# Value products in three parts a cycle of four key tiles, and scores partly one head at a time

### What is the reference?

```python
def _layernorm(x, axis=-1, eps=1e-05): ...
def _L0_xattn_ref(query, key, value, w_q, w_k, w_v, w_o, b_o):
    # NUM_HEADS = 16, D_K = 8
    Q = (query @ w_q.T).reshape(b, sq, NUM_HEADS, D_K).transpose(0, 2, 1, 3)
    K = (key @ w_k.T).reshape(b, sk, NUM_HEADS, D_K).transpose(0, 2, 1, 3)
    V = (value @ w_v.T).reshape(b, sk, NUM_HEADS, D_K).transpose(0, 2, 1, 3)
    scores = jnp.einsum('bhqd,bhkd->bhqk', Q, K) / math.sqrt(D_K)
    scores = scores + _alibi_bias(sq, sk, scores.dtype)[None]   # slope of the head * (k - q)
    attn = jax.nn.softmax(scores, axis=-1)
    ctx = jnp.einsum('bhqk,bhkd->bqhd', attn, V).reshape(b, sq, D_MODEL)
    return ctx @ w_o.T + b_o
# x (1, 1024, 128) float32, ctx_1024 (1, 6404, 128) float32
x = x + _L0_xattn_ref(_layernorm(x, axis=-1), ctx_1024, ctx_1024, ...)
x = x + _L0_ffn_ref(_layernorm(x, axis=-1), ...)   # top 3 of 64 experts, 128 -> 512 -> 128
```

### What does the change do?

- A unit's value products are cut at even distances into 38 parts (`PARTS`) of 348 or 352 columns in place of 52 of 256. A part that reaches over the edge of a burst has two pieces with their own matmuls (`part`).
- Four slots become a cycle with three places for products. The first product of a unit stands in the fifth place (`PART_LAG`), and of the 39 places of a unit one, the fourth after its change, is empty.
- The scores of tiles 4d and 4d+3 come in pairs, those of tiles 4d+1 and 4d+2 one head at a time, in the order `TURN`, with steps A or products between. The exponentials follow that order.
- Waits, the ring of banks, and the places of the copy, the fold and the transposes of maxima are fitted to the new order.

```diff
 SLOTS = 52
 EXPS = 2 * KT
 BURSTS = (KT + 1) // 2
-HALVES = 2 * BURSTS
+
+
+
+CYCLES = SLOTS // 4
+PLACES = 3
+PARTS = PLACES * CYCLES - 1
+PART_LAG = 4
 PRING = 5
 SBANKS = 3
-FOLD_AT = 8
+FOLD_CYCLE = 2
 CW = 512
 NCHUNK = (SKP + CW - 1) // CW
 
@@ -81,13 +87,29 @@
 
 
 
+TURN = ((0, 0), (0, 1), (1, 1), (1, 0), (2, 1), (2, 0), (3, 0), (3, 1))
+ORDER = [(4 * c + k, h) for c in range(CYCLES) for k, h in TURN if 4 * c + k < KT]
+TURN_OF = {kh: n for n, kh in enumerate(ORDER)}
+
+
+def exps_upto(kt):
+
+    return 1 + max(TURN_OF[k, h] for k in range(kt) for h in range(2))
+
+
+
+
+COPY_AFTER = 2, 0
+FOLD_TURN = TURN_OF[4 * FOLD_CYCLE, 1] + 1
+
 
 def ring_base(u):
-    return 1 + (2 * KT + 1) * min(u, 1) + (2 * KT + 2) * max(u - 1, 0)
+    return 1 + (EXPS + 1) * min(u, 1) + (EXPS + 2) * max(u - 1, 0)
 
 
 def ring_score(u, kt, h):
-    return ring_base(u) + 2 * kt + h + (1 if u and kt > FOLD_AT else 0)
+    n = TURN_OF[kt, h]
+    return ring_base(u) + n + (1 if u and n >= FOLD_TURN else 0)
 
 
 def ring_maxima(u):
@@ -95,17 +117,28 @@
 
 
 def ring_sums(u):
-    return ring_base(u + 1) + (2 * (FOLD_AT + 1) if u < NU - 1 else -1)
+    return ring_base(u + 1) + (FOLD_TURN if u < NU - 1 else -1)
 
 
 RING = {}
 for _u in range(NU):
     RING[ring_maxima(_u)] = "maxima", _u
     RING[ring_sums(_u)] = "sums", _u
-    for _kt in range(KT):
-        for _h in range(2):
-            RING[ring_score(_u, _kt, _h)] = "score", _u * EXPS + 2 * _kt + _h
+    for _kt, _h in ORDER:
+        RING[ring_score(_u, _kt, _h)] = "score", _u * EXPS + TURN_OF[_kt, _h]
 assert sorted(RING) == list(range(len(RING)))
+
+
+def part(n):
+
+    edges = [round(i * BURSTS * QH / PARTS / 4) * 4 for i in (n, n + 1)]
+    cuts = [edges[0]] + [b * QH for b in range(BURSTS) if edges[0] < b * QH < edges[1]] + [edges[1]]
+    return [(x // QH, x % QH, x % QH + y - x) for x, y in zip(cuts, cuts[1:])]
+
+
+def parts_upto(b):
+
+    return 1 + max(n for n in range(PARTS) for c, _, _ in part(n) if c <= b)
 
 
 def constants():
@@ -373,7 +406,7 @@
                     (_, pair), b = UNIT[u], u % 2
                     k0, k1 = PIECES[i], PIECES[i + 1]
                     if u >= 2:
-                        sp.wait_ge(s_exp, (u - 2) * EXPS + 2 * (k1 // P))
+                        sp.wait_ge(s_exp, (u - 2) * EXPS + exps_upto(k1 // P))
                     for h in range(2):
                         src = k_d[:, (2 * pair + h) * DK:(2 * pair + h + 1) * DK, k0:k1]
                         for r in range(2):
@@ -448,7 +481,7 @@
                 pool.wait_ge(s_v_done, len(VGROUPS))
                 for u, (s, pair) in enumerate(UNIT):
                     if u >= 2:
-                        pool.wait_ge(s_pv, (u - 1) * HALVES)
+                        pool.wait_ge(s_pv, (u - 1) * PARTS)
                     pool.tensor_copy(staged[:, u % 2, :, :, 0:DK], vals[:, :, 2 * pair:2 * pair + 2, :]).then_inc(s_vst, 1)
 
             @block.scalar
@@ -469,23 +502,23 @@
                     act.activation(values[:, k0 * D:k1 * D], bank(4 + g % 3, (k1 - k0) * D), ACT.Copy).then_inc(s_v_done, 1)
                 act.activation(warm[:], eps_t[:], ACT.Exp)
 
-                def exps(u, kt):
-                    n = u * BURSTS + kt // 2
-                    if kt % 2 == 0:
+                def exp(u, kt, h):
+                    n, e = u * BURSTS + kt // 2, u * EXPS + TURN_OF[kt, h]
+                    if TURN_OF[kt, h] == min(TURN_OF[k, i] for k in range(kt // 2 * 2, min(kt // 2 * 2 + 2, KT))
+                                             for i in range(2)):
                         if n >= PRING:
-                            act.wait_ge(s_pv, 2 * (n - PRING + 1))
+                            before, b = divmod(n - PRING, BURSTS)
+                            act.wait_ge(s_pv, before * PARTS + parts_upto(b))
                         elif n == 0:
 
                             act.wait_ge(s_kst, 64)
                             for i in range(len(K0_PIECES)):
                                 act.wait_ge(s_k0[i], 128)
-                    for h in range(2):
-                        e = u * EXPS + 2 * kt + h
-                        act.wait_ge(s_s, e + 1)
-                        act.activation(p_slot(u, kt, h), bank(4 + ring_score(u, kt, h) % SBANKS), ACT.Exp).then_inc(s_exp, 1)
+                    act.wait_ge(s_s, e + 1)
+                    act.activation(p_slot(u, kt, h), bank(4 + ring_score(u, kt, h) % SBANKS), ACT.Exp).then_inc(s_exp, 1)
 
                 def copy_sums(u):
-                    act.wait_ge(s_pv, (u + 1) * HALVES)
+                    act.wait_ge(s_pv, (u + 1) * PARTS)
                     if u:
                         act.wait_ge(s_folded, u)
                     act.activation(acc_copy[:], bank(7), ACT.Copy).then_inc(s_acc, 1)
@@ -499,9 +532,9 @@
 
                 for u in range(NU):
                     max_rows(u)
-                    for kt in range(KT):
-                        exps(u, kt)
-                        if kt == 4 and u:
+                    for kt, h in ORDER:
+                        exp(u, kt, h)
+                        if u and (kt, h) == COPY_AFTER:
                             copy_sums(u - 1)
                 copy_sums(NU - 1)
 
@@ -585,7 +618,7 @@
                         step(u, i)
                         if u == 0 and FIRST_K + i < NCHUNK:
                             k_rest(FIRST_K + i)
-                        if u >= 2 and i == SHIFT + FOLD_AT:
+                        if u >= 2 and i == SHIFT + 4 * FOLD_CYCLE:
                             normalise(u - 2)
                     max_columns(u)
                     if u == 0:
@@ -691,28 +724,26 @@
                         m = pe.transpose(bank(b, P, t * P), max_cols[:, t * P:(t + 1) * P], ident[:])
                     m.then_inc(s_mT, 1)
 
-                def scores(u, kt):
-                    if kt == 0:
+                def score(u, kt, h):
+                    if (kt, h) == ORDER[0]:
                         pe.wait_ge(s_mrow, 2 * (u + 1))
-                    for h in range(2):
-                        r = slice(h * HALF, (h + 1) * HALF)
-                        pe.matmul(bank(ring_bank(ring_score(u, kt, h))), keys[u % 2][r, kt * P:(kt + 1) * P],
-                                  queries[u % 3][r, :], start=True, stop=True).then_inc(s_s, 1)
+                    r = slice(h * HALF, (h + 1) * HALF)
+                    pe.matmul(bank(ring_bank(ring_score(u, kt, h))), keys[u % 2][r, kt * P:(kt + 1) * P],
+                              queries[u % 3][r, :], start=True, stop=True).then_inc(s_s, 1)
 
                 def pv(u, n):
-                    b, half = divmod(n, 2)
-                    kts = range(2 * b, min(2 * b + 2, KT))
-                    q = slice(half * (QH // 2), (half + 1) * (QH // 2))
-                    pe.wait_ge(s_exp, u * EXPS + 2 * (kts[-1] + 1))
                     if n == 0:
                         pe.wait_ge(s_vst, u + 1)
                         if u:
                             pe.wait_ge(s_acc, u)
-                    for kt in kts:
-                        for h in range(2):
-                            g = (kt % 2) * 2 + h
-                            m = pe.matmul(bank(7)[g * 32:(g + 1) * 32, q], staged[:, u % 2, kt, h, :],
-                                          p_slot(u, kt, h)[:, q], start=(n == 0), stop=(half == 1 and kt >= KT - 2))
+                    for b, q0, q1 in part(n):
+                        pe.wait_ge(s_exp, u * EXPS + exps_upto(min(2 * b + 2, KT)))
+                        for kt in range(2 * b, min(2 * b + 2, KT)):
+                            for h in range(2):
+                                g = (kt % 2) * 2 + h
+                                m = pe.matmul(bank(7)[g * 32:(g + 1) * 32, q0:q1], staged[:, u % 2, kt, h, :],
+                                              p_slot(u, kt, h)[:, q0:q1], start=(n == 0 and b == 0),
+                                              stop=(kt >= KT - 2 and q1 == QH))
                     m.then_inc(s_pv, 1)
 
                 def fold_sums(u):
@@ -725,29 +756,48 @@
                                       start=True, stop=True)
                     m.then_inc(s_folded, 1)
 
-                def b_slot(u, j):
-                    if u and j < 6:
-                        pv(u - 1, HALVES - 6 + j)
-                    elif u < NU and j >= 6:
-                        pv(u, j - 6)
-                    if u < NU and j < KT:
-                        scores(u, j)
-                    if u and j == FOLD_AT:
-                        fold_sums(u - 1)
-
-                for g in range((NU + 1) * SLOTS + SHIFT + FOLD_AT + 1):
-                    u, i = divmod(g, SLOTS)
-                    if g >= SLOTS + SHIFT:
-                        b_slot(*divmod(g - SLOTS - SHIFT, SLOTS))
+                def pv_place(u, x):
+
+                    if u >= 0 and x >= PART_LAG and u < NU:
+                        pv(u, x - PART_LAG)
+                    elif u > 0 and x < PART_LAG - 1:
```

(32 more changed lines are left out.)

### What did one profiled run look like?

One profiled execution on the slowest core, in us unless ns is written; L12 is line 12 of the kernel. 1 busy time (PEld: TensorE's weight loads), 2 busy tenths in 40 slices (PEclk: granted clock), 3 DMA queues, 4 the chain that ended last, 5 costly groups with the idle time before them and its releaser, 6 DMA issues. The chain is left out here.

```text
span 1372.2 us, 26538 instructions
## 1 busy us (share of the span) xinstructions
PE 1257.6 (92%) x11035; PEld 529.4 (39%) x11036; DVE 1097.6 (80%) x1171; ACT 976.3 (71%) x1789; POOL 100.4 (7%) x102
## 2 busy tenths in 40 slices
PE   3698999999999999999999999999999999733995
PEld 1255433333333333333333333333333334321553
DVE  7578999999999999999999999999999960251444
ACT  1112888888888888888888888888888889611432
POOL 5020000000000000000000000000000000024332
PEclk9655999999999999999999999999999999955998
DMA  5275015000010101000000000000000000331982
GB/s 164 47 280 138 32 46 158 35 26 34 22 36 20 40 19 40 20 36 24 33 27 29 28 29 28 31 25 35 22 37 23 11 2 1 109 121 47 352 307 71
DMA packets 39376, 88.60 MB, mean 65 GB/s; under 512 B 4450, under 2 KB 14358, under 8 KB 37344
## 3 DMA queue, kind: packets, MB, share of 16 engines
q1 hardware_dynamic: 35976, 79.92, 16.8%
q0 software_dynamic: 3280, 6.99, 2.0%
HBM read 70.28 MB, written 17.03 MB: 64 GB/s over the span
## 5 line engine op out<-in xcount | busy, mean ns | idle before, releaser
L553 DVE TENSOR_REDUCE chunk_max<-psum 128x2 f32<-128x988 f32 x832 | 981.7, 1186 | 84.0 <-PE psum L681 57.4
L485 ACT ACTIVATE probs<-psum 128x512 f32<-128x512 f32 x1632 | 883.4, 596 | 142.9 <-PE psum L699 117.2
L714 PE MATMUL psum<-probs,vstage 128*32 128x256 f32 x6528 | 530.3, 391 | 5.5 <-POOL vstage L452 4.9
L699 PE MATMUL psum<-queries,keys 64*128 64x512 f32 x1632 | 423.7, 498 | 2.9 <-ACT queries L497 1.8
L681 PE MATMUL psum<-keys,queries 64*128 64x494 f32 x1664 | 353.9, 412 | 17.5 <-DMA queries<-qc_d 14.3
L699 PEld LDWEIGHTS psum<-queries,keys 64*128 64x128 f32 x1632 | 165.7, 184 | 341.2 <-ACT probs L485 299.3
L714 PEld LDWEIGHTS psum<-probs,vstage 128*32 128x32 f32 x6528 | 131.8, 108 | 286.9 <-ACT probs L485 265.3
L681 PEld LDWEIGHTS psum<-keys,queries 64*128 64x128 f32 x1664 | 170.5, 193 | 44.8 <-issue 19.6
L452 POOL COPY vstage<-values 128x816 f32<-128x816 f32 x16 | 14.9, 935 | 948.9 <-PE psum L714 923.9
L923 ACT ACTIVATE vstage<-psum 128x512 f32<-128x512 f32 x32 | 19.1, 597 | 77.8 <-PE psum L1116 77.8
L1029 DVE TENSOR_TENSOR vstage<-psum,b_t 128x512 f32<-128x512 f32 x32 | 22.1, 692 | 44.5 <-PE psum L1126 44.5
(11 more groups left out here) (125 smaller groups left out, 399.6 us busy)
## 6 DMA issues: line engine op xcount, KB each, us to landing
w_late<-in_w SPq DMA_DIRECT2D x34, 512.0 KB, 6.9
w_pre<-in_w SPq DMA_DIRECT2D x30, 512.0 KB, 7.4
keys<-k_d SPq DMA_DIRECT2D x60, 128.0 KB
keys<-k_d SPq DMA_DIRECT2D x60, 120.0 KB
keys<-k_d SPq DMA_DIRECT2D x60, 96.0 KB
k_d<-probs SPq DMA_DIRECT2D x2, 2048.0 KB, 11.6
keys<-k_d SPq DMA_DIRECT2D x60, 64.0 KB
k_d<-vstage SPq DMA_DIRECT2D x2, 1216.0 KB, 13.3
```

The source lines that it names most:

```text
L485: act.activation(p_slot(u, kt, h), bank(4 + ring_score(u, kt, h) % SBANKS), ACT.Exp).then_inc(s_exp, 1)
L553: dve.tensor_reduce(chunk_max[:, o:o + 2], src[:, :, 0:AW], AX.X, ALU.max).then_inc(s_a_free, 1)
L699: pe.matmul(bank(ring_bank(ring_score(u, kt, h))), keys[u % 2][r, kt * P:(kt + 1) * P], queries[u % 3][r, :], start=True, stop=True).then_ ...
L714: m = pe.matmul(bank(7)[g * 32:(g + 1) * 32, q], staged[:, u % 2, kt, h, :], p_slot(u, kt, h)[:, q], start=(n == 0), stop=(half == 1 and k ...
```

### What were the times without the change?

| what | value |
|---|---|
| time, median of 3 runs | 1374.11 us (1370.78 to 1374.93) |
| the profiled execution's own time | 1373.99 us |
| span of its profile | 1372.2 us |
| TensorE busy | 1257.6 us (92%) |
| VectorE busy | 1097.6 us (80%) |
| ScalarE busy | 976.3 us (71%) |
| mean granted clock of TensorE | 0.934 |

### What was expected?

TensorE was taken as the bound: 2.2 us a unit saved by fewer parts, less 1.2 for cuts, net 1.0 times 16, gives 1358 us. With a little for uneven spacing it predicted 1361 us, between 1338 and 1398.

### What happened to the run time?

Change in run time: +0.77%.

The changed kernel takes 1383.0 us (median of 5 runs, 1380.81 to 1387.76) against 1374.11 us (median of 5 runs, 1370.78 to 1375.21). The ratio over all runs is 1.0077, with a 95% interval of 1.0052 to 1.0101; the quotient of the two medians is 1.0065. It is slower. Its profiled execution took 1383.0 us with a span of 1381.2 us.

A forecast was written before the change was run, and what follows sets the result against it.

The forecast's parts named there:

- TensorE is the bound and a shorter stream shortens the kernel: Steady stretch: TensorE busy 99.21 of 100 us, so a shorter stream saves at most some 4% of the 16 units.
- a product costs a fixed 0.16 us beside its columns: Weight loads at each value product's head cost 0.16 us; 14 fewer parts save 2.2 us a unit.
- the 24 cuts cost 0.05 us each: Parts cut by a burst's edge need second weights, at an estimated 0.05 us each, giving back 1.2 us a unit.
- lone scores are free: Score matmuls standing alone mostly neighbour a matmul of the other half of the rows, so they count at nothing.
- a lone score as dear as a pair: Lone scores cost 0.33 us, adding 4.3 us a unit: about 1425 us; chance of slower by over 0.3%: 0.30.
- I take off a little for uneven spacing: Maximum matmuls come 0.5 to 1.6 us apart and late products closely follow exponentials: 1361 us predicted after 1358.

The follow-up runs named there:

- both repairs: The changed kernel with the empty place filled (39 parts), the copy of the sums one exponential earlier and the division one step earlier: 1360.83 us (ratio 0.9903).

### Why was the prediction wrong?

The forecast was 1361 us, 13 us faster; the kernel became 9 us slower, at 1383.0. The main cause of the outcome: at each change of unit (a unit is two heads and 512 queries, 13 cycles of four slots) TensorE waits anew, for ScalarE's copy of the sums and its exponentials and for VectorE's division. With the other costs of the order there this takes 1.9 us a unit, as much as the wider products save; 0.05 us more in each steady cycle, a wait for ScalarE to free a bank, turns it into a loss of 0.4 us a unit. With the empty place filled, the copy one exponential earlier and the division one step earlier the kernel took 1360.8 us, 22 us less, with products and scores in the same order in its steady cycle. Of the 9.0 us between the two profiled executions 5.7 lie in the 14 middle units; of the 4.9 in the first and the last pass at least a part goes with the granted clock.

- **That TensorE is the bound and a shorter stream shortens the kernel: right, but with less room than it says.** In the steady stretch three products save 0.09 us a cycle, the matmuls between them cost 0.05 us more, and the cycle went from 4.92 to 4.89 us. The 0.05 us are the second score of one pair, which starts 0.05 us behind the end of the exponential that frees its bank, in each steady cycle.
- **That a product costs a fixed 0.16 us beside its columns: right, a little high.** Products of 256, 340 and 352 columns took 0.57, 0.71 and 0.73 us, which is 1.67 ns a column and 0.14 us fixed. The Trainium skill, TensorEngine Tiling (Array Packing), Key Properties, says that a change of tiling mode drains TensorE. The trace fits that, in that each product between the 64-row matmuls has this fixed price and a second set of matmuls in the same mode has nearly none; no run here tells such a drain from the first weight loads.
- **That the 24 cuts cost 0.05 us each: wrong.** A part in two pieces took 0.73 to 0.75 us, as an uncut one did (0.73): 0.005 us more at equal columns, and 0.01 to 0.02 where one piece had 28 columns. So the saving in products was 52 x 0.57 - 38 x 0.73 = 1.9 us a unit, where 1.0 was counted. This error went the other way.
- **That lone scores are free: right.** With them alone in the kernel before it took 1373.9 us. The strongest way to be slower, a lone score as dear as a pair, did not come about.
- **"I take off a little for uneven spacing": the step that failed.** The sum went by the steady slot only, and took off 3 us in all (1358 to 1361 us) for everything else. The first four cycles of a unit hold 11 products of 0.73 us in place of 16 of 0.57, 1.1 us less, and yet took 22.56 us for 21.79: 1.9 us a unit of new waits and costs of order, 30 us in 16 units, as much as all that was saved. About 0.8 us of it lie around the empty place, where TensorE waits 1.2 us for 0.44 in the kernel before. 0.55 us is the division of the folded sums, since it went with the division one step earlier (1376.1 us). Filling the empty place took 0.12 us from a unit, and the copy one exponential earlier with the place filled 0.59 us (1378.3 and 1369.5 us). What is left of the 1.9 us was not taken apart. Leaving the place empty saved next to nothing in products either: those of a unit take 27.7 us in 38 parts and 27.8 in 39.
- **Not foreseen: the clock in the last pass.** There no step A fills the gaps. In the changed kernel the granted clock fell to 1.2 GHz for 3.4 us. The pass took 59.6 us for 57.2; by an estimate 1.7 of the 2.4 us are the 3.4 us at half the clock.

That the kernel with all three repairs came out at 1360.8 us, the forecast's own number, is in part luck: it saves 1.8 us a unit in products, where 1.0 net was counted, and loses half of that again to waits and costs of order that are left.

### What carries over to other kernels?

A change of a software pipeline's rhythm has to be counted a second time at the places where the pipeline is refilled: list what other engines must do there (a copy, a division, a bank to be freed), and how far behind the last thing they wait for the matmul that needs them will come. A place left empty in TensorE's order is no saving if the matmuls behind it wait for another engine anyway. And, as far as these runs go, a small task of another engine is best put into the idle time ahead of its long instructions: moving one division ahead of one reduction was worth 7 us of 1383.

### What did the runs show of the hardware?

Cut products cost next to nothing. The second set of weights was loaded under the matmuls of the first, though both use all 128 rows and the same four groups of columns. The Trainium skill, TensorE: Matmul & The Clock Gate, Part 3, The mechanism ("What overlaps and what doesn't"), says that weight loads overlap with matmuls only when the row group differs; the paragraph ahead of it also lets loads into a background weight buffer go ahead of matmuls under way. Here the measurement differs from the first of the two and fits the second: 0.73 us with 8 as with 16 loads and matmuls, and the 16 loads are over 0.30 us after the part began.

The clock fell in the last pass of all three kernels whose unit has an empty place, and in none of the five without; in the one with the scores back in pairs (1464.9 us) it fell for 3.4 us, and once more for 3.4 us in the steady stretch. Windows of that pass, each up to the fall and then behind it, of the changed kernel:

```profile
1132.40:1139.40 7.00, 6.23 (x39) 2.57 (x40) 0.00 (x0) 5.93 (x12) 0.00 (x0) 0.99 0.00 0
1139.40:1142.80 3.40, 3.40 (x28) 1.47 (x31) 0.00 (x0) 2.61 (x6) 0.00 (x0) 0.51 0.00 0
```

of the kernel with the earlier division and the place still empty:

```profile
1123.50:1129.40 5.90, 5.16 (x34) 2.17 (x34) 0.00 (x0) 5.16 (x11) 0.00 (x0) 1.00 0.00 0
1129.40:1146.50 17.10, 17.10 (x115) 7.64 (x107) 0.43 (x2) 9.02 (x18) 0.00 (x0) 0.50 0.00 1
```

and of the one with both repairs, where the clock stayed at 1.00:

```profile
1113.20:1120.20 7.00, 6.92 (x57) 3.17 (x61) 0.00 (x0) 6.16 (x13) 0.00 (x0) 1.00 0.01 2
```

TensorE was busy 6.23 of 7.00 and 5.16 of 5.90 us before it fell, and 6.92 of 7.00 where it didn't; in the kernel before it was 6.42 of 7.00 and the clock stayed. The second kernel had 17.1 us at 1.2 GHz, and its last pass took 65.0 us, against 59.6 in the changed kernel and 58.0 with both repairs. The first two have the same order there and differ in how long the clock stayed low, so that length varies from one execution to the next. So the waits may cost twice, once as waits and once by the clock; that the empty place is the cause is only suggested by eight profiles, one for each kernel, and was not tested by itself.
